# A LayerNorm and value stage with later loads, and a local attention with values and denominators in separate PSUM banks

**Profile.** How to read it: one execution, slowest core, us unless ns; L and a number is a source line. 1 busy time by engine, 2 the same in 40 slices (tenths; PEclk the granted TensorE clock), 3 DMA queues, 4 the chain that set the end, 5 groups by cost and what they waited for, 6 DMA issues and landing times.

```text
span 2455.9 us, 31868 instructions; the slowest of 8 cores (2442.2 to 2455.9 us)
## 1 busy us (share of the span) xinstructions
PE 2119.8 (86%) x9744; PEld 858.1 (35%) x9936; DVE 986.7 (40%) x1431; ACT 1189.6 (48%) x1473; POOL 775.2 (32%) x983
## 2 busy tenths in 40 slices
PE   4899999999978787667999999997777899999994
PEld 2432222222223332223444444442222344444443
DVE  5644444444425745656222212125665522222213
ACT  2169999999995226675232112004666423112100
POOL 2222222222204536564312511225555321321100
PEclk8899999999999998999999999999989899999996
DMA  8120000000014501020464465520002164545437
GB/s 207 33 44 9 10 1 9 10 1 1 1 69 91 180 1 18 5 39 14 65 91 61 66 88 77 100 43 10 9 5 47 27 98 60 81 74 76 82 60 248
DMA packets 59359, 135.73 MB, mean 55 GB/s; under 512 B 6464, under 2 KB 11072, under 8 KB 59200
## 3 DMA queue, kind: packets, MB, share of 16 engines
q0 software_dynamic: 45376, 84.95, 23.2%
q1 hardware_dynamic: 13824, 48.75, 6.2%
HBM read 201.83 MB, written 16.78 MB: 89 GB/s over the span
## 4 chain that ended last, share of the span: by engine, by line
PE 65%; ACT 10%; issue 8%; DMA 8%; DVE 5%; POOL 3%; DVEq 0%; SPq 0%; ACTq 0%; another core or an unknown queue 0%; POOLq 0%
PE SC L1572 23%; PE CX L1663 6%; PE CX L670 6%; PE FL L1663 6%; PE SC L656 5%; ACT E L709 5%; PE FL L556 4%; PE FL L988 3%; DMA x1s<-xt 2%; PE SC L493 2%; PE SC L952 2%; PE FL L1223 2%; DMA wvo<-wv_r 2%; PE CX L1168 2%; ACT Ei L1143 2%
## 5 line engine op out<-in xcount | busy, mean ns | idle before, releaser
L1572 PE MATMUL SC<-hn,w 128*128 128x512 bf16 x2698 | 600.9, 382 | 20.5 <-DVE h L1599 11.8
L709 ACT ACTIVATE E<-SC,negB 128x1024 bf16<-128x1024 f32 x512 | 539.1, 1119 | 24.0 <-PE SC L656 21.1
L1572 PEld LDWEIGHTS SC<-hn,w 128*128 128x128 bf16 x2752 | 270.3, 98 | 350.0 <-issue 31.7
L1599 DVE SCALAR_TENSOR_TENSOR h<-SC,params,gg 128x512 bf16<-128x512 f32 (+1 forms) x176 | 131.9, 750 | 495.2 <-ACT gg L1583 486.0
L1583 ACT ACTIVATE gg<-SC,params 128x512 bf16<-128x512 f32 x168 | 115.2, 687 | 436.7 <-PE SC L1572 436.6
L670 PE MATMUL CX<-E,va 128*128 128x512 bf16 x995 | 298.4, 381 | 5.1 <-issue 2.5
L656 PE MATMUL SC<-qT,kT 64*128 64x512 bf16 x1024 | 201.0, 386 | 40.3 <-ACT E L709 32.8
L592 POOL TENSOR_TENSOR sq<-qraw 128x512 bf16<-128x512 bf16 x64 | 66.6, 1040 | 351.8 <-DVE qraw L567 351.8
L556 PE MATMUL FL<-hT,wqk 128*128 128x512 bf16 x496 | 173.5, 386 | 1.3 <-issue 1.3
L1663 PE MATMUL CX<-h,w 128*128 128x512 bf16 x691 | 153.9, 379 | 3.1 <-DMA w<-w_t 2.4
L1541 POOL DMA_DIRECT2D w<-w1g_t x84 | 45.0, 535 | 349.5 <-PE SC L1572 348.0
(11 more groups left out here) (151 smaller groups left out, 2652.4 us busy)
## 6 DMA issues: line engine op xcount, KB each, us to landing
w<-w_t POOLq DMA_DIRECT2D x64, 352.0 KB, 5.9
w<-w1a_t POOLq DMA_DIRECT2D x84, 256.0 KB, 5.0
w<-w1g_t POOLq DMA_DIRECT2D x84, 256.0 KB, 4.2
ctxT<-x SPq DMA_DIRECT2D x16, 512.0 KB, 19.7
xt<-x SPq DMA_DIRECT2D x16, 512.0 KB, 4.5
x1s<-xt SPq DMA_DIRECT2D x16, 512.0 KB, 5.3
xr<-x1s SPq DMA_DIRECT2D x16, 512.0 KB, 5.8
out<-xr SPq DMA_DIRECT2D x16, 512.0 KB, 6.7
```

The lines of the kernel that those rows point to most:

```text
L709: e.activation(E[n % 4], SC[n % 2], AF.Exp, bias=negB[:, g % 2:g % 2 + 1], scale=0.125).then_inc(*ex.up(g, n))
L1572: m = e.matmul(ps, w1[w1_slot(ms, k)][:, c * 128:(c + 1) * 128], hn[:, c, hf * 512:(hf + 1) * 512], start=c == 0, stop=c == 7)
L1599: e.scalar_tensor_tensor(h2[r, u, hf * 512:(hf + 1) * 512], SC[0][r, b], b1a_sb[r, l, u:u + 1], gg[n % 2][r, :], ALU.add, ALU.mult).then_i ...
```

**Starting point.**

| what | before |
|---|---|
| median of 3 runs | 2459.55 us (2452.18 to 2464.39) |
| the profiled execution, slowest core | 2458.3 us, span 2455.9 us |
| busy PE / PE weight loads | 2119.8 us (86%) / 858.1 us (35%) |
| busy ACT / DVE / POOL | 1189.6 / 986.7 / 775.2 us |
| chain that ended last | PE 65%, ACT 10%, issue 8%, DMA 8%, DVE 5%, POOL 3% |
| mean granted TensorE clock | 0.957 |

**Reference program.**

```python
x = x + attn(layernorm(x), Wq, Wk, Wv, Wo)   # 16 heads of 64, 3d rope, full softmax over 2048 tokens
y = layernorm(x)                              # not affine
for l in range(2):
    h = shift_token(y)                        # half of the features come from the token before
    q, k, v = split(h @ wqkv[l])              # 8 heads of 64
    q, k = rotary_xpos(l2norm(q) * qs, l2norm(k) * ks)
    o = local_attention(q, k, v)              # windows of 512 keys, own and previous, causal
    y = y + o @ wo[l]
    h = layernorm(shift_token(y)) * lg + lb
    a, g = split(h @ w1[l] + b1[l])
    y = y + (a * gelu(g)) @ w2[l] + b2[l]
out = x + y
```

**Modification.** Three places change.

First stage: the loads of tile 4 and later, and of the constants, are issued only once earlier tiles are normalised; the normalisation moves from DVE to ACT; the value projection uses four banks of 512 columns in place of two of 1024, takes the first weight half for four tiles and then the second half, and begins one tile earlier; the ones of `va` are written in 16 pieces.

Local attention: the context product becomes four matmuls of 64 stationary columns where there were two of 128. Both heads' values go to the first bank (partitions 0 to 63 and 64 to 127), both heads' denominators, from a constant tile of ones, to the second. The reciprocal and the scaling then take all 128 partitions in one instruction. POOL squares before it masks.

Behind the local attention: centring moves from POOL to DVE, casts from POOL to ACT, the orders of all engines change, and the reciprocal root of slices 2 and 3 moves behind the feed-forward's first half.

```diff
@@ sp_ln1
-            for t in (1, 2, 3, 4):
+            for t in (1, 2, 3):
                 sp_x_tile(e, t)
+            e.wait_ge(*h_rdy.at(0))
+            sp_x_tile(e, 4)
+            e.dma_start(par, dw["par"]).then_inc(*cst.up("par", by=16))
+            e.wait_ge(*h_rdy.at(1))
             e.dma_start(b_rep, dw["bv_rep"]).then_inc(*bvr.up("bv", by=16))
+            e.wait_ge(*h_rdy.at(2))
             sp_x_tile(e, 5)
...
@@ act_ln1
+                    e.activation(nmr[:, i:i + 1], rstd[:, i:i + 1], AF.Identity,
+                                 scale=nmean[:, i:i + 1]).then_inc(*rrs.up(0, t, "mean"))
...
+                    e.activation(h1[i], XS[t % 8], AF.Identity, bias=nmr[:, i:i + 1],
+                                 scale=rstd[:, i:i + 1]).then_inc(*h_rdy.up(t))
@@ pe_v
-                i = e.matmul(SC[t % 2][:, h * 512:(h + 1) * 512], HT(c, t * 128, 128),
-                             wvo[:, c, h * 512:(h + 1) * 512], start=c == 0, stop=c == 7)
+                i = e.matmul(BANK[n % 4], HT(c, t * 128, 128), wvo[:, c, h * 512:(h + 1) * 512],
+                             start=c == 0, stop=c == 7)
@@ pe_ictx
                 for h in range(2):
-                    i = e.matmul(CX[:, h * 512 + q0:h * 512 + q0 + n], vi[:, p, kc, h:h + 2, :].rearrange("p a d -> p (a d)"),
-                                 exps(M)[:, h, col:col + n], ...)
+                    e.matmul(CX[64 * h:64 * h + 64, q0:q0 + n], vi[:, p, kc, 2 * h, :],
+                             exps(M)[:, h, col:col + n], start=first, stop=final)
+                for h in range(2):
+                    i = e.matmul(CX[64 * h:64 * h + 64, 512 + q0:512 + q0 + n], ones,
+                                 exps(M)[:, h, col:col + n], start=first, stop=final)
@@ act_irecip
-            e.activation(rdi[0:64, :], CAi[64:128, :], AF.Ln).then_inc(*di_l.up(l, p, s, 0))
-            e.activation(rdi[64:128, :], CBi[0:64, :], AF.Ln).then_inc(*di_l.up(l, p, s, 1))
+            e.activation(rdi, CBi, AF.Ln).then_inc(*di_l.up(l, p, s))
@@ dve_ictx_scale
-            for h, c in ((0, CAi), (1, CBi)):
-                r = slice(64 * h, 64 * h + 64)
-                e.tensor_tensor(cxi[r, p, s * 512:(s + 1) * 512], c[r, :], rdi[r, :], ALU.mult)...
+            e.tensor_tensor(cxi[:, p, s * 512:(s + 1) * 512], CAi, rdi, ALU.mult).then_inc(*ci_out.up(l, p, s, 1))
@@ pool_iattn
-                pool_mask(e, l, M)
                 if p < 3 and not odd and i >= 1:
                     pool_qi_square(e, l, p + 1, i - 1)
+                pool_mask(e, l, M)
...
@@ dve_iwo_rest
-            for c in range(4):
+            for c in range(3, 8):
+                dve_iwo_add(e, l, 2, c - 3)
+                dve_ln_center(e, l, 0, c)
+                dve_ln_scale(e, l, 0, c)
...
@@ pool_iwo_rest
-            for k in range(3, 8):
-                pool_ln_center(e, l, 0, k)
-            for c in range(4, 8):
-                pool_iwo_cast(e, l, 1, c)
-            for k in range(8, 16):
-                pool_ln_center(e, l, 0, k)
```

More of the change, by code:

```diff
@@ L240, in build_program @@
         qs_sb, qsr_sb, ks_sb, ksr_sb = [par[:, a:a + 2] for a in (152, 154, 156, 158)]
+        ones = SB("ones", [128, 64], BF16)
         eps5 = SB("eps5", [128, 1], F32); eps18 = SB("eps18", [128, 1], F32)
@@ L389, in sp_ln1 @@
                 sp_x_tile(e, t)
+        V_ORDER = ([(t, 0) for t in range(4)] + [(t, 1) for t in range(4)]
+                   + [(t, h) for t in range(4, NT) for h in range(2)])
+        V_STEP = {th: n for n, th in enumerate(V_ORDER)}
         def dve_row_stats(e, ph, t, src):
@@ L399, in dve_row_stats @@
             e.bn_aggr(bnm[:, t % 2, :], bns[:, t % 2, :]).then_inc(*bst.up(ph, t))
+            if ph == 0:
+                e.wait_ge(*bst.at(ph, t))
+                e.tensor_scalar(nmean[:, t % 2:t % 2 + 1], bnm[:, t % 2, 0:1], -1.0, None, ALU.mult,
+                                ALU.bypass).then_inc(*bst.up(ph, t, "neg"))
         def act_row_rstd(e, ph, t):
@@ L409, in dve_ln1 @@
         def dve_ln1(e):
+            e.memset(ones, 1.0).then_inc(*ini.up("ones"))
             e.memset(eps5, 1e-5).then_inc(*ini.up("eps5"))
@@ L412, in dve_ln1 @@
             e.memset(ln125, float(np.log(0.125))).then_inc(*ini.up("ln125"))
-            for t in range(NT + 7):
+            for t in range(NT + 5):
                 if t < NT:
@@ L416, in dve_ln1, with dve_v_evict @@
                     dve_row_stats(e, 0, t, XS[t % 8])
[L417 to L422, removed]
+                s, r = divmod(t - 6, 4)
+                for j in (2 * s, 2 * s + 1):
+                    if r == 0 and 0 <= s < 4:
+                        dve_qk_raw(e, 0, j)
+                    elif r == 1 and 0 <= s < 4:
+                        dve_qk_sin(e, 0, j)
+                    elif r == 2 and 0 <= s < 4:
                         dve_qk_max(e, 0, j)
-                if 6 <= t < NT + 6:
-                    if t == 6:
+                if 5 <= t < NT + 5:
+                    if t == 5:
                         e.wait_ge(*bvr.at("bv"))
[L427 to L433, removed]
-            dve_bound(e, 0)
[L436 to L447, removed]
+                    dve_v_evict(e, 2 * t - 10)
+                    dve_v_evict(e, 2 * t - 9)
+            dve_bound(e, 0)
+        def dve_v_evict(e, n):
+            t, h = V_ORDER[n]
+            e.wait_ge(*v_mm.at(n))
+            pairs = lambda a: a.rearrange("p (a d) -> p a d", a=8)
+            e.tensor_tensor(va[:, t, :, 2 * h, :], pairs(BANK[n % 4]), pairs(b_rep[:, h * 512:(h + 1) * 512]),
+                            ALU.add).then_inc(*v_ev.up(n))
         def act_ln1(e):
@@ L456, in act_ln1 @@
                     act_row_rstd(e, 0, t)
+                    i = t % 2
+                    e.wait_ge(*bst.at(0, t, "neg"))
+                    e.wait_ge(*rrs.at(0, t))
+                    e.activation(nmr[:, i:i + 1], rstd[:, i:i + 1], AF.Identity,
+                                 scale=nmean[:, i:i + 1]).then_inc(*rrs.up(0, t, "mean"))
+                    e.wait_ge(*rrs.at(0, t, "mean"))
+                    if t >= 2:
+                        e.wait_ge(*h_tp.at(t - 2))
+                    e.activation(h1[i], XS[t % 8], AF.Identity, bias=nmr[:, i:i + 1],
+                                 scale=rstd[:, i:i + 1]).then_inc(*h_rdy.up(t))
                 if t >= 1:
@@ L471, in pool_ln1 @@
             pool_wqk(e, 0)
-            e.memset(va[:, :, :, 1, :], 1.0).then_inc(*vones.up("ones"))
             for s in range(4):
@@ L480, in pool_ln1, with pe_v @@
                     pool_qk_sum(e, 0, j)
+                for t in range(4 * s, 4 * s + 4):
+                    e.memset(va[:, t, :, 1, :], 1.0).then_inc(*vones.up(t))
+            vones.up("ones", by=0)
             for c in range(DC):
                 if c == 0:
-                    e.wait_ge(*v_mm.at(NT - 1, 1))
+                    e.wait_ge(*v_mm.at(2 * NT - 1))
                 e.dma_start(wvo[:, c, :], dw["wo_r"][c]).then_inc(*wo_ld.up(c, by=16))
[L486 to L492, removed]
-                    i = e.matmul(SC[t % 2][:, h * 512:(h + 1) * 512], HT(c, t * 128, 128),
-                                 wvo[:, c, h * 512:(h + 1) * 512], start=c == 0, stop=c == 7)
-                i.then_inc(*v_mm.up(t, h))
+        def pe_v(e, n):
+            t, h = V_ORDER[n]
+            e.wait_ge(*hT_ev.at(t))
+            if n >= 4:
+                e.wait_ge(*v_ev.at(n - 4))
+            for c in range(DC):
+                if t == 0 and c % 2 == 0:
+                    e.wait_ge(*wv_ld[4 * h + c // 2].at("wv"))
+                i = e.matmul(BANK[n % 4], HT(c, t * 128, 128), wvo[:, c, h * 512:(h + 1) * 512],
+                             start=c == 0, stop=c == 7)
+            i.then_inc(*v_mm.up(n))
         def pe_ln1(e):
             e.wait_ge(*idl.at("idb"))
[L499 to L503, removed]
+            for t in range(NT + 4):
+                s, r = divmod(t - 4, 4)
+                if r == 3 and s >= 0:
+                    for j in (2 * s, 2 * s + 1):
                         pe_qk_norm(e, 0, j)
@@ L512, in pe_ln1 @@
                     i.then_inc(*h_tp.up(t))
[L513 to L516, removed]
+                if 3 <= t < NT + 3:
+                    pe_v(e, 2 * t - 6)
+                    pe_v(e, 2 * t - 5)
+                if 0 <= s < 4:
                     for j in (2 * s, 2 * s + 1):
@@ L1163, in pe_ictx @@
                 e.wait_ge(*ci_ev.at(*(l, p, s - 1) if s else (l, p - 1, 3)))
-            if M == 0:
-                e.wait_ge(*vi_one.at(l))
             for k, (kc, q0, n, col, w) in enumerate(parts):
+                first, final = m == FIRST_UNIT[s], m == LAST_UNIT[s] and k == len(parts) - 1
                 for h in range(2):
-                    i = e.matmul(CX[:, h * 512 + q0:h * 512 + q0 + n], vi[:, p, kc, h:h + 2, :].rearrange("p a d -> p (a d)"),
-                                 exps(M)[:, h, col:col + n],
-                                 start=m == FIRST_UNIT[s],
```

(73 more changed lines are left out.)

58 lines of the change are left out of this document (20 added, 38 removed).

**After the run.** Faster: a run takes 3.0% less time than it did.

The changed kernel takes 2383.68 us (median of 4 executions, 2380.68 to 2390.99). Its ratio to the kernel before is 0.9699, 95% interval 0.9658 to 0.9740: 3.0% faster. The forecast was 2424 us, 2396 to 2454 us, so the gain is about twice what was expected. In some executions the cores of one die run at a lower clock; the ratios leave out those that it made clearly longer, and a trace that shows it is read on the other die.

What follows compares the result with a forecast made beforehand. The prediction took value-weight transfer, then PE, to bound the first stage, hand-overs the local attention, and saw PE idling behind it. 2459.6 - 16 - 14 - 6 gave about 2424 us, range 2396 to 2454 us.

Steps and rivals of the forecast that it cites:

- The first stage: In the first stage, held-back loads start the first value product near 28 us; PE bounds the rest; 16 us less.
- The local attention: Both local attention layers: fewer Ln and products, POOL's earlier square, overlapping column halves; about 7 us less each, 14 in all.
- the strongest rival: Local attention: 64-column matmuls don't overlap, 33.6 us more PE work per layer, kernel near 2475 us; slower by over 0.5%: 0.09.
- Behind the attention: Behind the attention, PE idles 15 of 59 us; new order and fewer table loads give perhaps 3 us a layer, 6.

**Why the prediction was right in its direction and half too small.**

The main cause of the result: PE stood less between engines, and so kept its clock, in three places that did nothing else. In the profiled executions 18.3 us went in the first stage, 21.7 us in the two local attentions and 29.0 us behind them, of 72.4 us in all, while PE's work stayed: over the whole kernel it stands for 239 to 254 us where it stood for 304 to 312 us, and is busy for 2123 to 2130 us, before 2137 to 2143 us. The largest single thing behind the attention is one that the forecast only brushed: the reciprocal root that moved out of the first feed-forward. With that alone put back the kernel took 2401.3 us in place of 2383.7 us, and the stretches with it took 15.1 us more.

**The first stage, forecast -16 us, measured -18.3 us.** The size came out by luck. The forecast put it down to weights that land earlier because other loads are held back, so that the first value product starts near 28 us; behind that, PE's work was to stay and bound the rest. In the kernel before, the first value product already starts at 27.56 us. In the changed kernel it starts at 21.85 us, and with the old order of loads alone put back at 21.66 us: the loads don't set it. With that order the stage took 125.8 us against 123.2 us, so holding the loads back brought 2.6 us. And no time was gained up to 46 us: there PE waited for the last value weights until 46.28 us, and now it waits 15.4 us for the q weights, until 46.35 us. What it did before that differs. The first tile took both halves of the value weights, so that PE had only that tile's products, 14 of 16, behind it at 46 us; the changed kernel takes the first half for four tiles and has 32 done by 31 us. The whole gain lies in the stretch that the forecast left as it was. From 46 us to its end the kernel before needed 95.5 us, with PE busy for 82.72 us at a mean clock of 0.91; now it is 77.2 us, busy for 74.00 us at 0.96. Of PE's 12.8 us of idle time there, 8.0 us were two waits for VectorE's normalised tile, which are gone. How the gain divides between the split of the weights, the earlier start, the banks and the normalisation on ScalarE stays open.

**The local attention, forecast -14 us, measured -21.7 us.** The mechanism was right: one Ln and one product fewer per reciprocal, and POOL's square ahead of its mask. What was mis-sized is how they combine. With the old layout of the context product alone put back the two stretches took 334.5 us, with the mask first again 333.4 us, against 318.3 us with both changes and 340.0 us with neither. Each change by itself is worth about 6 us (6 and 10 us as medians over the eight cores); together they bring 21.7 us (25.3 us). The forecast's 14 us is near what the two are worth one by one. One reason is seen in the waits: with only POOL's order changed, the norm matmul no longer waits for POOL's square (18.5 us before) but 27.1 us for VectorE, where it had waited 12.0 us before and waits 18.0 us with both changes. The clock belongs to it: its mean is 0.94 in both stretches of the changed kernel, 0.93 and 0.89 in the kernel before, and 0.89 to 0.92 with one part put back.

**The 64-column matmuls, the strongest rival, forecast to overlap.** They do. Four of them hold PE for 0.56 us where two of full width held it for 0.53 us.

**Behind the attention, forecast -6 us, measured -29.0 us.** This is the step that failed: "The new order and fewer table loads give perhaps 3 us a layer". The number was a guess from the idle time of one stretch of 59 us. The table loads act outside of that stretch, in the middle of the feed-forward, where the window wasn't looked at. There, twice in each layer, ScalarE left its unit work for Ln and Exp and two table loads of 1.28 us, VectorE's product came late, and PE stood for 2.84 us. Behind about half of these waits (17 of 32 over the eight cores) the granted clock then fell to its lower level, as with 0.52 and 0.63 in two windows of 2 us. With the root put back alone, two waits cost 6.0 us and each fall of the clock another 1.5 us; the stretches grew by 15.1 us. With the orders and engines put back and the root left late they grew by 11.8 us. The two make 26.9 of the 29.0 us.

**What helped in the order.** PE's wait for the additions fell from 16.9 to 7.4 us in layer 0. It wasn't the move of the centring from POOL to VectorE that did this: with the centring alone back on POOL the wait fell further, to 3.9 us, the stretches were 3.5 and 4.0 us shorter, and the kernel took 2372.1 us, the fastest of all that were run. That part of the change works against the rest.

**What to carry to other kernels.**

A short detour of one engine in a stage where PE is full, such as two table loads for a few small functions, is worth looking for by name: its price is PE's wait and, at some places, time at the lower clock behind it. Here it was 3.0 us at each of four places, and 1.5 us more where the clock fell, 15 us in all. Two changes in one loop of hand-overs can be worth more together than one by one, here 21.7 us against 5.5 and 6.6 us, as a wait that goes can leave another in its place; putting a stretch back in parts shows that. And when work is moved between engines and reordered in one step, try the order alone: here the order was the gain and the move a loss.

**What the runs showed of the hardware.**

Two matmuls of 64 stationary columns that write the lower and the upper half of one PSUM bank's partitions start 3 ns apart and hold PE for 0.24 us at 512 columns, where one full-width matmul holds it for 0.215 us; the denominators' pair goes into the second bank right behind them.

A wait of PE of 2.84 us was followed by windows of 2 us with a granted clock of 0.52 and 0.63 in the kernel before, and 0.50 and 0.82 with the root put back; in the changed kernel the stretch runs at 1.00 throughout. The wait alone doesn't decide it: behind other waits of 2.84 us in the same stretches, 15 of 32 before and 14 of 32 with the root put back, the clock stayed at 1.00. What sets the two kinds apart was not found.

A VectorE product with both operands in SBUF, 128x512 f32, took 0.68 us as a rule, but single ones took 4.64 us in the kernel before and 4.63 us with the old orders put back, while POOL ran its subtractions and the casts behind them. The Trainium skill, page "SBUF — State Buffer", section "Summary: rules for kernel authors", says that of a VectorE operation with two SBUF inputs and a GpSimd operation that reads SBUF the second to issue is blocked until the first finishes. These rows agree, but the rule didn't decide the time: with POOL centring and the new orders the longest was 1.75 us. In the local attention the same kind of product (a sum times the reciprocal norm, for q and for k) took 0.74 and 0.77 us in the mean before, 1.29 and 1.11 us when POOL squares first, and 0.84 and 0.82 us with the mask first; the stretch got shorter all the same.
